# A transformer block with conditioned norms: the opening in another order

## Chip, core and metric
The kernel runs on one NeuronCore of a Trainium2 chip. The metric is the device time of one execution in microseconds. The core has five engines that run side by side, each through its own list of instructions in order: TensorE (PE), VectorE (DVE), ScalarE (ACT), GpSimd (POOL) and SyncE (SP, here only a queue for DMAs). They wait for each other by semaphores.

## The reference
128 sequences of 32 tokens and 128 features; one condition vector for each. 16 heads of 8 features, 512 hidden features.
```python
ada = (c @ W_ada + b_ada)[:, None, :]
shift1, scale1, gate1, shift2, scale2, gate2 = split(ada, 6)
h = layernorm(x) * (1 + scale1) + shift1
Q, K, V = h @ Wq + bq, h @ Wk + bk, h @ Wv + bv
attn_out = softmax(Q K^T / sqrt(8)) V @ Wo + bo      # per head
x = x + gate1 * attn_out
h = layernorm(x) * (1 + scale2) + shift2
x = x + gate2 * (gelu(h @ W1 + b1) @ W2 + b2)
```

## The kernel before
The tokens are cut into 8 blocks (NS) of 16 sequences, 512 columns each. A block is two "units" for attention: scores(n), less_max(n), exps(n), prob_transposes(n, j), values(n) and normalize_heads(n) with n = 2t and 2t+1 for block t. (A "pair" of blocks shares one set of buffers; a unit is sometimes called a pair, since it holds two groups of 128 tokens: the third pair is unit 2, the first half of block 1.) Then eight rounds of feed-forward follow.

The order is written out by hand, one list for each engine. `attend(t)` is one round of it: in it TensorE makes the queries and values of block t+1 and the keys of block t+2, scores(2t+1) and scores(2t+2). GpSimd's `normalize(u)` makes xn of block u, TensorE transposes it, VectorE's `scale_h(u)` multiplies by (1+scale), GpSimd's `shift(u)` adds the shift. From block 2 on, `high_of_h` and `low_of_h` split h in two parts and the products run on parts (`split_product`).

Scores need the keys expanded: in `kexp` each of 8 slots keeps the features of one head per half of the partitions and zeros elsewhere. For blocks 0 and 1 this is done by masking, one instruction for each slot and half block of 256 columns (ScalarE's `place_k`, L602; VectorE's L886 for four slots of the first). From block 2 on ScalarE's `mask_k(t)` (L611) writes two masked copies `kTm`, and SP's `expand_k(t)` (L206) copies them by eight DMAs to `kexp`; scores(2t) waits for all of them (`kexp_in`).

The opening is what stands before `attend(1)` in each list, and differs from the rounds. Block 0 comes in two halves and is normalized by VectorE and ScalarE. The conditions are products of W_ada with the transposed condition (`condition`, L459; an f32 product of TensorE is two passes); their bias, and the biases bk, bq, bv, are loaded as rows of `bias_rows[0]`, transposed by TensorE and added by VectorE in `take_conditions`. A second tile takes bo, b2 and b1. SP's list loads both halves of block 0, block 1, then these rows, blocks 2 and 3, the other rows, Wo, blocks 4 and 5. TensorE's clock has two levels, 1.2 and 2.4 GHz; the profile gives the granted one as 0.5 and 1.

## Time and profile before
| | us |
|---|---|
| median of 3 runs (179.81 to 181.96) | 179.9 |
| the profiled execution | 180.3 |
| its span | 178.5 |
| busy: PE, DVE, ACT, POOL | 155.9, 142.0, 115.7, 96.0 |

The span runs from the first to the last instruction; 1.8 us of the execution lie around it. Busy time of PE is 87% of the span: it is short of full in the first 40 us and in the feed-forward rounds. The page's strip of 40 slices of 4.5 us shows this for PE, one digit per tenth:
```profile
PE   1588568789999999999999999969999988979981
PEclk9999997999999999999999999999999999999996
```

### The profile page before, as it was taken

To read this page: it belongs to the slowest core of one execution; us is meant where nothing else is said; L and a number is where in the kernel's file an instruction comes from. 1 tells how busy PE (TensorE), PEld (TensorE's weight loads), DVE (VectorE), ACT (ScalarE), POOL (GpSimd) and SP (SyncE) were. 2 spreads that over 40 slices of the span, in tenths; PEclk is the share of its full clock that TensorE was granted. 3 is DMA by queue.
4 is the path that set the end of the run, shared out by engine and by line. 5 is a ranking of instruction groups with operands and counts; after the bars stand their busy time and mean duration, and the time that the engine had idled before them with its cause. 6 is when DMAs were issued, how large, how long until landed. Compare 5 with 4: busy or idle time off the path is not lost.

```text
span 178.5 us, 5340 instructions
## 1 busy us (share of the span) xinstructions
PE 155.9 (87%) x2121; PEld 116.3 (65%) x2121; DVE 142.0 (80%) x323; ACT 115.7 (65%) x188; POOL 96.0 (54%) x99
## 2 busy tenths in 40 slices
PE   1588568789999999999999999969999988979981
PEld 0354245467776868777767777755888866868750
DVE  3798975799989999999898999748897673937862
ACT  2248299386776664684656636397878595879940
POOL 7349935429059382380742906940298898955000
PEclk9999997999999999999999999999999999999996
DMA  5920171135462523535426120000020110102112
GB/s 150 306 60 0 44 203 60 33 68 92 85 103 51 95 47 72 94 61 93 66 69 96 37 59 2 6 4 0 0 59 4 59 57 1 59 0 62 59 59 59
DMA packets 13270, 11.29 MB, mean 63 GB/s; under 512 B 1711, under 2 KB 11198, under 8 KB 13246
## 3 DMA queue, kind: packets, MB, share of 16 engines
q1 hardware_dynamic: 12382, 10.30, 26.6%
q10 hardware_dynamic: 864, 0.66, 1.3%
q8 instruction: 17, 0.28, 0.6%
q14 instruction: 7, 0.06, 0.1%
HBM read 3.35 MB, written 2.10 MB: 31 GB/s over the span
## 4 chain that ended last, share of the span: by engine, by line
PE 59%; POOL 20%; ACT 8%; DVE 4%; issue 3%; DMA 2%; SPq 1%; ACTq 0%; POOLq 0%
PE ps_o L397 13%; PE ps_p L383 9%; PE ps_s L373 9%; POOL xn L275 4%; POOL rstd L253 4%; PE ps_b L415 4%; POOL hT L280 4%; POOL h_lo L284 4%; POOL xn L272 3%; PE ps_b L421 2%; ACT kexp L602 2%; ACT probT L633 2%; PE ps_q L334 2%; PE ps_q L336 2%; PE ps_q L335 2%
## 5 line engine op out<-in xcount | busy, mean ns | idle before, releaser
L280 POOL TENSOR_TENSOR hT<-hT,adaT 128x512 f32<-128x512 f32 x15 | 18.0, 1200 | 40.4 <-DVE hT L746 40.4
L633 ACT ACTIVATE probT<-ps_p 128x512 f32<-128x512 f32 x32 | 19.2, 599 | 29.6 <-PE ps_p L383 29.6
L802 DVE TENSOR_TENSOR hid_lo<-hid,hid_hi 128x512 fp32r<-128x512 f32 x32 | 23.6, 739 | 13.8 <-ACT hid L659 13.7
L397 PEld LDWEIGHTS ps_o<-vexp,probT 128*32 128x32 f32 x1024 | 23.5, 110 | 11.3 <-issue 7.9
L284 POOL TENSOR_TENSOR h_lo<-hT,h_hi 128x512 fp32r<-128x512 f32 x14 | 17.9, 1281 | 21.1 <-ACT h_hi L647 21.1
L397 PE MATMUL ps_o<-vexp,probT 128*32 128x36 f32 x1024 | 25.3, 199 | 2.7 <-ACT probT L633 2.7
L762 DVE TENSOR_REDUCE smax<-ps_s 128x32 f32<-128x1024 f32 x16 | 19.6, 1223 | 3.1 <-PE ps_s L373 3.0
L253 POOL TENSOR_TENSOR rstd<-var,minus_half 128x4 f32<-128x4 f32 (+1 forms) x17 | 18.0, 1059 | 5.7 <-DVE var L738 4.5
L383 PE MATMUL ps_p<-ident,prob 128*128 128x128 f32 x128 | 20.2, 280 | 0.7 <-ACT probT L633 0.7
L373 PE MATMUL ps_s<-kexp,qT 64*32 64x256 f32 x512 | 19.1, 410 | 1.7 <-DVE qT L891 1.7
L766 DVE TENSOR_TENSOR sdif<-ps_s,smax 128x1024 f32<-128x1024 f32 x16 | 19.6, 1224 | 0.6
L383 PEld LDWEIGHTS ps_p<-ident,prob 128*128 128x128 f32 x128 | 14.2, 140 | 8.8 <-issue 7.0
L627 ACT ACTIVATE prob<-sdif 128x1024 f32<-128x1024 f32 x16 | 16.9, 1058 | 1.8 <-DVE sdif L766 1.8
L275 POOL TENSOR_TENSOR xn<-xn,rstd 128x512 f32<-128x512 f32 x15 | 17.0, 1132 | 1.2
L272 POOL TENSOR_TENSOR xn<-x_sb,mv 128x512 f32<-128x512 f32 x15 | 16.3, 1083 | 0.0
L647 ACT ACTIVATE h_hi<-hT 128x512 fp32r<-128x512 f32 x14 | 8.9, 636 | 11.1 <-POOL hT L280 11.0
L726 DVE BATCH_NORM_STATS2 bn<-x_sb 128x6 f32<-128x128 f32 x64 | 14.2, 275 | 1.6 <-DMA x_sb<-in_x_dram 1.6
L373 PEld LDWEIGHTS ps_s<-kexp,qT 64*32 64x32 f32 x512 | 8.2, 112 | 5.9 <-DVE qT L891 2.7
L746 DVE TENSOR_TENSOR hT<-ps_x,adaT 128x512 f32<-128x512 f32 x15 | 10.2, 680 | 1.6 <-PE ps_x L328 1.6
L602 ACT ACTIVATE kexp<-ps_k,kbias,kmask 128x256 f32<-128x256 f32 x24 | 11.3, 609 | 0.0
L658 ACT ACTIVATE hid_hi<-ps_s,biasT 128x512 fp32r<-128x512 f32 x16 | 10.9, 683 | 0.2
L659 ACT ACTIVATE hid<-ps_s,biasT 128x512 f32<-128x512 f32 x16 | 11.0, 689 | 0.0
(150 smaller groups left out, 343.1 us busy)
## 6 DMA issues: line engine op xcount, KB each, us to landing
kexp<-kTm SPq DMA_DIRECT2D x48, 64.0 KB, 2.3
vexp<-vx SPq DMA_DIRECT2D x32, 72.0 KB, 2.0
...
```

The lines of the kernel that those rows point to most:

```text
L253: pool.tensor_tensor(rstd[:, c], var[:, c], minus_half[:, 0:c.stop - c.start], ALU.pow).then_inc(rstd_ready, 1)
L272: pool.tensor_tensor(xn3, x3, along_features(mv[:, c, 0]), ALU.subtract).then_inc(xn_sub, 1)
L275: pool.tensor_tensor(xn3, xn3, along_features(rstd[:, c]), ALU.mult).then_inc(xn_ready, 1)
L280: pool.tensor_tensor(h, h, ada(SHIFT2 if u >= NS else SHIFT1, u % NS), ALU.add).then_inc(h_ready, 1)
L284: pool.tensor_tensor(h_lo[u % 2][:, :], hT[u % 2][:, :], h_hi[u % 2][:, :], ALU.subtract).then_inc(hlo_ready, 1)
L373: last = nc.tensor.matmul(ps_s[b * N:(b + 1) * N, o:o + HR * N], qT[p][rows, q], kexp[p][rows, :, q], start=True, stop=True)
L383: last = nc.tensor.transpose(ps_p[:, g * P:(g + 1) * P], prob[n % 2][:, o:o + P], ident[:, :])
L397: last = nc.tensor.matmul(ps_o[b * N:(b + 1) * N, o:o + Q4 * VW], probT[n % 2][:, j, g * P + b * N:g * P + (b + 1) * N], vexp[p][:, :, ((n ...
L633: nc.scalar.activation(probT[n % 2][:, j, :], ps_p[:, :], ACT.Copy).then_inc(probT_ready, 1)
L762: nc.vector.tensor_reduce(smax[n % 2][:, :], heads, axis=AX.X, op=ALU.max).then_inc(max_ready, 1)
L766: nc.vector.tensor_tensor(pair_heads(sdif[n % 2]), heads, smax[n % 2][:, :].unsqueeze(2).to_broadcast([P, 2 * H, N]), ALU.subtract).then_i ...
L802: nc.vector.tensor_tensor(hid_lo[:, c, :], hid[:, c, :], hid_hi[:, c, :], ALU.subtract).then_inc(hid_lo_ready, 1)
```

## The change
It rewrites the opening. (1) The bias of the conditions comes in by a second product that adds to the first: a stationary tile of two rows, b_ada and a row with ones at the scales, times a moving tile of ones. The conditions are then copied, the first two by ScalarE. All other biases sit in one tile with one transpose; its six loads and that of b_ada stand ahead of x block 1 in SP's list. (2) TensorE runs 26 transposes of the identity into an unused bank, in groups of 10, 8, 4 and 4. (3) GpSimd does shift(1) behind the first cast of the weights. (4) VectorE takes four of the eight key pieces of block 1's first half, from a product of its own in another bank; ScalarE does four of its eight pieces of the second half later, in attend(1). (5) The lists of TensorE, ScalarE and VectorE are reordered: the first block's second half comes later, less_max(0) earlier, the later conditions behind the values of block 1, project_k(2) into attend(1), and mask_k(2) behind take_q(2).
```diff
@@ -56,11 +56,13 @@
 w2_sb = sb("w2_sb", [P, FC * D])
-bias_rows = [sb(f"bias_rows{i}", [P, P]) for i in range(2)]
-NB0, NB1 = 9, 2 + FC
-biasT = sb("biasT", [P, NB0 + NB1])
+bias_rows = sb("bias_rows", [P, P])
+NB = 5 + FC
+biasT = sb("biasT", [P, NB])
+ada_rows = sb("ada_rows", [2, 6 * D])
+ones2 = sb("ones2", [2, B])
 obias = sb("obias", [P, 1])
-ADA_B, Q_B, K_B, V_B, O_B, F2_B, F1_B = 0, 6, 7, 8, NB0, NB0 + 1, NB0 + 2
+K_B, Q_B, V_B, O_B, F2_B, F1_B = range(6)
 kmask = sb("kmask", [P, HR])
...
@@ -174,25 +176,23 @@
 
-    def load_row(i, src, r, n):
-        sp.dma_start(bias_rows[i][r:r + n, :], src.rearrange("(r p) -> r p", p=P)).then_inc(rows_in[i], 16)
+    def load_row(src, r, n):
+        sp.dma_start(bias_rows[r:r + n, :], src.rearrange("(r p) -> r p", p=P)).then_inc(rows_in, 16)
 
     for i in range(2):
         c, b = (FIRST, SECOND)[i], slice(i * BS // 2, (i + 1) * BS // 2)
         sp.dma_start(tokens(0)[:, c].rearrange("p (g d) -> p g d", g=SB // 2),
                      x[b].rearrange("(g b) q d -> (b q) g d", g=SB // 2)).then_inc(x0_in[i], 16)
+    sp.wait_ge(ada_rows_ready, 3)
+    sp.dma_start(ada_rows[0:1, :], b_ada.rearrange("(o d) -> o d", o=1)).then_inc(ada_rows_in, 16)
+    sp.wait_ge(rows_zero, 1)
+    for r, src in ((K_B, bk), (Q_B, bq), (V_B, bv), (O_B, bo), (F2_B, b2)):
+        load_row(src, r, 1)
+    load_row(b1, F1_B, FC)
     load_x(1)
-    sp.wait_ge(rows_zero, 2)
-    load_row(0, b_ada, ADA_B, 6)
-    load_row(0, bk, K_B, 1)
-    load_row(0, bq, Q_B, 1)
-    load_row(0, bv, V_B, 1)
     load_x(2)
     load_x(3)
-    load_row(1, bo, 0, 1)
-    load_row(1, b2, 1, 1)
-    load_row(1, b1, 2, FC)
-    sp.dma_start(wo_sb[:, :], Wo).then_inc(w_late_in, 16)
+    sp.dma_start(wo_sb[:, :], Wo).then_inc(wo_in, 16)
     load_x(4)
@@ -236,9 +236,13 @@
 def _(pool):
-    for i in range(2):
-        pool.memset(bias_rows[i][:, :], 0.0).then_inc(rows_zero, 1)
     pool.memset(zeros[:, :], 0.0).then_inc(zeros_ready, 1)
+    pool.memset(ada_rows[:, :], 0.0).then_inc(ada_rows_ready, 1)
+    pool.wait_ge(ada_rows_ready, 1)
+    for r in (SCALE1, SCALE2):
+        pool.memset(ada_rows[:, r * D:(r + 1) * D], 1.0).then_inc(ada_rows_ready, 1)
+    pool.memset(bias_rows[:, :], 0.0).then_inc(rows_zero, 1)
+    pool.memset(ones2[:, :], 1.0).then_inc(ones_ready, 1)
     pool.memset(ident[:, :], 0.0).then_inc(id_zero, 1)
@@ -290,10 +294,11 @@
         pool.tensor_copy(hi[:, :], whole[:, :]).then_inc(whi_ready, 1)
+        if i == 0:
+            shift(1)
         pool.wait_ge(whi_ready, i + 1)
         pool.tensor_tensor(lo[:, :], whole[:, :], hi[:, :], ALU.subtract).then_inc(wlo_ready, 1)
     normalize(2)
-    shift(1)
     pool.memset(vexp[1][:, :, :, :], 0.0).then_inc(vexp_zero, 1)
@@ -357,8 +362,8 @@
             pe.wait_ge(k0_act, n + 1)
-            if n == 0:
-                pe.wait_ge(k0_dve, 1)
+            if n % 2 == 0:
+                pe.wait_ge(k0_dve, t + 1)
         elif n % 2 == 0:
@@ -456,7 +461,13 @@
     def condition(r, bank):
-        return nc.tensor.matmul(bank, wada_sb[:, r * D:(r + 1) * D], condT[:, :], start=True, stop=True)
+        own = slice(r * D, (r + 1) * D)
+        nc.tensor.matmul(bank, wada_sb[:, own], condT[:, :], start=True, stop=False)
+        return nc.tensor.matmul(bank, ada_rows[:, own], ones2[:, :], start=False, stop=True)
+
+    def warm_up(count):
+        for _ in range(count):
+            nc.tensor.transpose(ps_k[:, 0:P], ident[:, :], ident[:, :])
 
@@ -465,24 +476,30 @@
     pe.wait_ge(id_ready, 1)
+    warm_up(10)
     pe.wait_ge(cond_in, 16)
     nc.tensor.transpose(ps_b[:, 0:P], cond_sb[:, :], ident[:, :]).then_inc(setupT_ready, 1)
-    pe.wait_ge(rows_in[0], 16 * 4)
-    nc.tensor.transpose(ps_p[:, 0:P], bias_rows[0][:, :], ident[:, :]).then_inc(setupT_ready, 1)
+    warm_up(8)
     pe.wait_ge(condT_ready, 1)
     pe.wait_ge(ada01_in, 16)
+    pe.wait_ge(ada_rows_in, 16)
+    pe.wait_ge(ones_ready, 1)
     condition(SHIFT1, ps_o[:, 0:B])
     condition(SCALE1, ps_o[:, B:2 * B]).then_inc(ada_ps, 1)
+    warm_up(4)
     pe.wait_ge(xn0a_ready, 1)
     first_transposes(ps_x, 0)
-    pe.wait_ge(xn0b_ready, 1)
-    pe.wait_ge(biasT_ready, 1)
-    first_transposes(ps_p, 1)
+    pe.wait_ge(rows_in, 16 * 6)
+    nc.tensor.transpose(ps_q[:, 0:P], bias_rows[:, :], ident[:, :]).then_inc(setupT_ready, 1)
+    warm_up(4)
     pe.wait_ge(wk_in, 16)
     pe.wait_ge(h0_ready, 1)
     product(ps_s[:, T:T + HALF], wk_sb, hT[0][:, FIRST], k0_ps)
     product(ps_s[:, 0:HALF], wk_sb, hT[0][:, FIRST], k0_ps)
+    pe.wait_ge(xn0b_ready, 1)
+    first_transposes(ps_p, 1)
     pe.wait_ge(wq_in, 16)
+    pe.wait_ge(biasT_ready, 1)
     product(ps_q[:, 0:HALF], wq_sb, hT[0][:, FIRST], q0_ps)
@@ -492,30 +509,27 @@
     scores(1)
+    prob_transposes(0, 0)
     pe.wait_ge(h_ready, 1)
+    product(ps_b[:, 0:HALF], wk_sb, hT[1][:, FIRST], k0_ps)
     pe.wait_ge(k0_act, 2)
     product(ps_k[:, :], wk_sb, hT[1][:, :], k_ps)
-    prob_transposes(0, 0)
-    pe.wait_ge(q_early, 2)
+    prob_transposes(0, 1)
     product(ps_q[:, :], wq_sb, hT[1][:, :], q_ps)
     xn_transposes(2)
-    prob_transposes(0, 1)
-    pe.wait_ge(ada25_in, 16)
-    for r in (GATE1, SHIFT2, SCALE2, GATE2):
-        last = condition(r, ps_b[:, (r - GATE1) * B:(r - GATE1 + 1) * B])
-    last.then_inc(ada_ps, 1)
     values(0)
     scores(2)
     pe.wait_ge(q_early, 3)
     product(ps_q[:, :], wv_sb, hT[1][:, :], v_ps)
+    pe.wait_ge(ada25_in, 16)
+    pe.wait_ge(k0_dve, 2)
+    for r in (GATE1, SHIFT2, SCALE2, GATE2):
+        last = condition(r, ps_b[:, (r - GATE1) * B:(r - GATE1 + 1) * B])
+    last.then_inc(ada_ps, 1)
+    pe.wait_ge(wo_in, 16)
     pe.wait_ge(ada_ready, 2)
-    pe.wait_ge(rows_in[1], 16 * 3)
-    nc.tensor.transpose(ps_b[:, 0:P], bias_rows[1][:, :], ident[:, :]).then_inc(setupT_ready, 1)
-    pe.wait_ge(w_late_in, 48)
-    pe.wait_ge(biasT_ready, 2)
     nc.tensor.matmul(ps_b[:, 0:1], wo_sb[:, :], biasT[:, V_B:V_B + 1],
                      start=True, stop=True).then_inc(obias_ps, 1)
-    project_k(2)
 
@@ -524,6 +538,8 @@
         prob_transposes(n - 1, 1)
+        if t == 1:
+            project_k(2)
         if t + 1 < NS:
@@ -592,16 +608,16 @@
     act.dma_start(wq_sb[:, :], Wq).then_inc(wq_in, 16)
-    act.dma_start(wv_in[:, :], Wv).then_inc(wv_raw_in, 16)
     act.wait_ge(zeros_ready, 1)
     nc.scalar.activation(prob[0][:, 0:1], zeros[:, :], ACT.Exp).then_inc(table_loaded, 1)
+    act.dma_start(wv_in[:, :], Wv).then_inc(wv_raw_in, 16)
     act.dma_start(wada_sb[:, 2 * D:6 * D], W_ada[:, 2 * D:6 * D]).then_inc(ada25_in, 16)
 
     def place_k(t, slots, src, c):
         for h in slots:
             last = nc.scalar.activation(kexp[t][:, h, c], src, ACT.Identity,
                                         scale=kmask[:, h:h + 1], bias=kbias[:, h:h + 1])
-        last.then_inc(k0_act, 1)
+        return last
 
@@ -658,8 +674,9 @@
 
-    act.wait_ge(setupT_ready, 1)
-    nc.scalar.activation(condT[:, :], ps_b[:, 0:P], ACT.Copy).then_inc(condT_ready, 1)
+    act.wait_ge(ada_ps, 1)
+    nc.scalar.activation(adaT[:, SHIFT1:GATE1, :].rearrange("p r b -> p (r b)"), ps_o[:, 0:2 * B],
+                         ACT.Copy).then_inc(ada_ready, 1)
     act.wait_ge(nmr_ready, 1)
@@ -668,27 +685,32 @@
     act.wait_ge(k0_ps, 2)
-    place_k(0, range(HR // 2, HR), ps_s[:, 0:HALF], FIRST)
+    place_k(0, range(HR // 2, HR), ps_s[:, 0:HALF], FIRST).then_inc(k0_act, 1)
+    act.wait_ge(q0_ps, 1)
+    nc.scalar.activation(qT[0][:, FIRST], ps_q[:, 0:HALF], ACT.Identity,
+                         bias=biasT[:, Q_B:Q_B + 1]).then_inc(q_early, 1)
     act.wait_ge(k0_ps, 3)
-    place_k(0, range(HR), ps_k[:, 0:HALF], SECOND)
+    place_k(0, range(HR), ps_k[:, 0:HALF], SECOND).then_inc(k0_act, 1)
     exps(0)
     take_probT(0, 0)
     act.wait_ge(k_ps, 1)
-    place_k(1, range(HR), ps_k[:, FIRST], FIRST)
+    place_k(1, range(HR // 2, HR), ps_k[:, FIRST], FIRST).then_inc(k0_act, 1)
     take_probT(0, 1)
     exps(1)
+    place_k(1, range(HR // 2), ps_k[:, SECOND], SECOND)
     high_of_h(2)
-    place_k(1, range(HR), ps_k[:, SECOND], SECOND)
 
     def attend(t):
         n = 2 * t
         take_probT(n - 1, 0)
         if t == 1:
-            mask_k(2)
+            place_k(1, range(HR // 2, HR), ps_k[:, SECOND], SECOND).then_inc(k0_act, 1)
         take_probT(n - 1, 1)
         exps(n)
         if t + 1 < NS:
             take_q(t + 1)
+        if t == 1:
+            mask_k(2)
         high_of_h(t + 2)
@@ -698,7 +720,7 @@
         if t == 1:
-            act.wait_ge(w_late_in, 48)
+            act.wait_ge(w_late_in, 32)
             high_of_weights(((w1_hi, w1_sb), (w2_hi, w2_sb)))
@@ -834,36 +856,15 @@
     first_stats(0)
-    first_stats(1)
+    dve.wait_ge(setupT_ready, 1)
+    nc.vector.tensor_copy(condT[:, :], ps_b[:, 0:P]).then_inc(condT_ready, 1)
     dve.wait_ge(rstd_ready, 1)
     for g in range(2):
         c = slice(g * D, (g + 1) * D)
         last = nc.vector.tensor_scalar(xn[0][:, c], x_sb[:, c], mv[:, g, 0:1], rstd[:, g:g + 1],
                                        ALU.subtract, ALU.mult)
     last.then_inc(xn0a_ready, 1)
-    dve.wait_ge(rstd_ready, 2)
-    nc.vector.scalar_tensor_tensor(nmr[:, :], mv[:, 2:4, 0], -1.0, rstd[:, 2:4],
-                                   ALU.mult, ALU.mult).then_inc(nmr_ready, 1)
-
-    dve.wait_ge(setupT_ready, 2)
-    nc.vector.tensor_copy(biasT[:, 0:NB0], ps_p[:, 0:NB0]).then_inc(biasT_ready, 1)
-    dve.wait_ge(biasT_ready, 1)
-    dve.wait_ge(kmask_ready, 2)
-    nc.vector.tensor_scalar(kbias[:, :], kmask[:, :], biasT[:, K_B:K_B + 1], None,
-                            ALU.mult).then_inc(kbias_ready, 1)
-    nc.vector.tensor_scalar(kbias2[:, :], kmask2[:, :], biasT[:, K_B:K_B + 1], None,
-                            ALU.mult).then_inc(kbias_ready, 1)
-
-    def take_conditions(r0, r1, bank, count):
-        dve.wait_ge(ada_ps, count)
-        for r in range(r0, r1):
-            last = nc.vector.tensor_scalar(adaT[:, r, :], bank[:, (r - r0) * B:(r - r0 + 1) * B],
-                                           biasT[:, ADA_B + r:ADA_B + r + 1],
-                                           1.0 if r in (SCALE1, SCALE2) else 0.0, ALU.add, ALU.add)
-        last.then_inc(ada_ready, 1)
-
-    take_conditions(SHIFT1, GATE1, ps_o, 1)
-    dve.wait_ge(ada_ready, 1)
+    first_stats(1)
 
@@ -875,44 +876,58 @@
 
+    def place_k(t, slots, src, c):
+        for h in slots:
+            last = nc.vector.tensor_scalar(kexp[t][:, h, c], src, kmask[:, h:h + 1], kbias[:, h:h + 1],
+                                           ALU.mult, ALU.add)
+        return last
+
+    dve.wait_ge(ada_ready, 1)
     first_h(ps_x, 0)
-    first_h(ps_p, 1)
+    dve.wait_ge(rstd_ready, 2)
+    nc.vector.scalar_tensor_tensor(nmr[:, :], mv[:, 2:4, 0], -1.0, rstd[:, 2:4],
+                                   ALU.mult, ALU.mult).then_inc(nmr_ready, 1)
+    dve.wait_ge(setupT_ready, 2)
+    nc.vector.tensor_copy(biasT[:, :], ps_q[:, 0:NB]).then_inc(biasT_ready, 1)
+    dve.wait_ge(biasT_ready, 1)
+    dve.wait_ge(kmask_ready, 2)
+    nc.vector.tensor_scalar(kbias[:, :], kmask[:, :], biasT[:, K_B:K_B + 1], None,
+                            ALU.mult).then_inc(kbias_ready, 1)
+    nc.vector.tensor_scalar(kbias2[:, :], kmask2[:, :], biasT[:, K_B:K_B + 1], None,
+                            ALU.mult).then_inc(kbias_ready, 1)
     stats_in(1)
-    finish_stats(1)
-
     dve.wait_ge(k0_ps, 1)
     dve.wait_ge(kbias_ready, 1)
-    for h in range(HR // 2):
-        last = nc.vector.tensor_scalar(kexp[0][:, h, FIRST], ps_s[:, T:T + HALF], kmask[:, h:h + 1],
-                                       kbias[:, h:h + 1], ALU.mult, ALU.add)
-    last.then_inc(k0_dve, 1)
+    place_k(0, range(2), ps_s[:, T:T + HALF], FIRST)
+    first_h(ps_p, 1)
+    place_k(0, range(2, HR // 2), ps_s[:, T:T + HALF], FIRST).then_inc(k0_dve, 1)
+    finish_stats(1)
+    less_max(0)
 
     def early_q(dst, src):
         nc.vector.tensor_scalar(dst, src, biasT[:, Q_B:Q_B + 1], None, ALU.add).then_inc(q_early, 1)
 
-    dve.wait_ge(q0_ps, 1)
-    early_q(qT[0][:, FIRST], ps_q[:, 0:HALF])
+    dve.wait_ge(q0_ps, 2)
+    dve.wait_ge(q_early, 1)
+    early_q(qT[0][:, SECOND], ps_b[:, 0:HALF])
+    v_blocks(0)
+    scale_h(1)
     stats_in(2)
     finish_stats(2)
-    less_max(0)
-    dve.wait_ge(q0_ps, 2)
-    early_q(qT[0][:, SECOND], ps_b[:, 0:HALF])
-    scale_h(1)
-    v_blocks(0)
     less_max(1)
+    dve.wait_ge(k0_ps, 4)
+    place_k(1, range(HR // 2), ps_b[:, 0:HALF], FIRST).then_inc(k0_dve, 1)
     dve.wait_ge(q_ps, 1)
     early_q(qT[1][:, :], ps_q[:, :])
     scale_h(2)
     stats_in(3)
     finish_stats(3)
-    take_conditions(GATE1, 6, ps_b, 2)
     normalize_heads(0)
+    v_blocks(1)
+    dve.wait_ge(ada_ps, 2)
+    nc.vector.tensor_copy(adaT[:, GATE1:6, :].rearrange("p r b -> p (r b)"), ps_b[:, :]).then_inc(ada_ready, 1)
     stats_in(4)
     finish_stats(4)
-    v_blocks(1)
-    dve.wait_ge(setupT_ready, 3)
-    nc.vector.tensor_copy(biasT[:, NB0:NB0 + NB1], ps_b[:, 0:NB1]).then_inc(biasT_ready, 1)
-    dve.wait_ge(biasT_ready, 2)
     dve.wait_ge(obias_ps, 1)
```

## Rows read from the trace of the kernel before
**Rows 1.** Stages: busy PE, PEld, DVE, ACT, POOL; then PE clock, DMA, GB/s.
```profile
40.00:60.00 20.00, 20.00 (x380) 15.06 (x364) 18.73 (x40) 13.62 (x21) 12.15 (x11) 1.00 0.46 82
```
**Rows 2.** Chain of waits, opening: start us, us, what.
```profile
3.32 2.85 DMA bias_rows<-in_L_cond_bv_dram
...
8.23 0.43 DVE hT L874
...
19.92 1.01 POOL hT L280
...
23.18 3.64 ACT kexp L602 x8
...
43.26 0.86 PE ps_b L415 x2
```
**Rows 3.** Timeline, POOL's fills: start us, us, engine, line, operation, tiles.
```profile
0.73 0.34 POOL L240 MEMSET bias_rows<- 128x128 f32 x2 [0.29 <-POOLq L998]
...
1.50 0.29 POOL L244 TENSOR_SCALAR_AFFINE_SELECT ident<-ident 128x128 f32<-128x128 f32 x1 [0.25 <-POOL ident L242]
...
1.95 2.04 POOL L249 MEMSET vexp<- 128x2304 f32 x1
...
4.44 0.71 POOL L253 TENSOR_TENSOR rstd<-var,minus_half 128x2 f32<-128x2 f32 x1 [0.45 <-DVE var L834]
```
**Rows 4.** Timeline of PE, passes of 128 columns early and later.
```profile
6.49 1.06 PE L459 MATMUL ps_o<-condT,wada_sb 128*128 128x128 f32 x4
...
24.11 1.06 PE L459 MATMUL ps_b<-condT,wada_sb 128*128 128x128 f32 x8
```
**Rows 5.** Timeline of PE around the two rises of its clock, and two stages.
```profile
11.09 1.06 PE L456 MATMUL ps_q<-hT,wq_sb 128*128 128x256 f32 x2
...
13.56 1.78 PE L373 MATMUL ps_s<-kexp,qT 64*32 64x256 f32 x32 [0.56 <-DVE qT L891]
...
15.28 0.70 PE L456 MATMUL ps_b<-hT,wq_sb 128*128 128x256 f32 x2
...
27.45 1.71 PE L397 MATMUL ps_o<-vexp,probT 128*32 128x36 f32 x64 [2.28 <-ACT probT L633]
...
28.00:30.00 2.00, 2.00 (x73) 1.51 (x75) 0.77 (x3) 2.00 (x6) 1.15 (x1) 0.67 0.06 14
30.00:32.00 2.00, 2.00 (x26) 0.67 (x11) 1.93 (x10) 2.00 (x6) 2.00 (x3) 0.50 0.00 0
```
**Rows 6.** Timeline of DVE and POOL, pieces of legs 2 and 3.
```profile
7.06 0.23 DVE L852 TENSOR_SCALAR kbias<-kmask,biasT 128x8 f32<-128x8 f32 x1
...
11.22 1.90 DVE L886 TENSOR_SCALAR kexp<-ps_s,kmask,kbias 128x256 f32<-128x256 f32 x4
...
14.84 0.46 POOL L294 TENSOR_TENSOR wk_lo<-wk_sb,wk_hi 128x128 fp32r<-128x128 f32 x1
...
16.79 1.01 POOL L253 TENSOR_TENSOR rstd<-var,minus_half 128x4 f32<-128x4 f32 x1
...
18.27 0.68 DVE L746 TENSOR_TENSOR hT<-ps_x,adaT 128x512 f32<-128x512 f32 x1
...
18.86 0.70 DVE L755 STREAM_TRANSPOSE vx<-ps_o 128x512 f32<-128x512 f32 x1
```
**Rows 7.** Timeline, all engines and SP's queue, stats 4 to scores(4).
```profile
34.13 0.86 DVE L726 BATCH_NORM_STATS2 bn<-x_sb 128x6 f32<-128x128 f32 x4
...
35.52 1.22 DVE L762 TENSOR_REDUCE smax<-ps_s 128x32 f32<-128x1024 f32 x1
...
35.72 1.44 ACT L611 ACTIVATE kTm<-ps_k,kbias,kmask 128x512 f32<-128x512 f32 x2
...
37.19 5.46 SPq L206 DMA_DIRECT2D kexp<-kTm  x8
...
38.03 1.06 ACT L627 ACTIVATE prob<-sdif 128x1024 f32<-128x1024 f32 x1 [0.39 <-DVE sdif L766]
...
39.00 0.67 ACT L618 ACTIVATE qT<-ps_q,biasT 128x512 f32<-128x512 f32 x1
...
40.77 0.66 PE L410 MATMUL ps_b<-ident,attn 128*128 128x128 f32 x4
...
44.47 1.45 ACT L611 ACTIVATE kTm<-ps_k,kbias,kmask 128x512 f32<-128x512 f32 x2 [0.28 <-DMA kexp<-kTm]
...
45.55 1.09 PE L373 MATMUL ps_s<-kexp,qT 64*32 64x256 f32 x32
```

More of the change, by code:

```diff
@@ L107, in dit_block @@
         x0_in = [sem(f"x0_in{i}") for i in range(2)]
-        (cond_in, ada01_in, ada25_in, wk_in, wq_in, wv_raw_in, w_late_in) = map(sem, (
-            "cond_in", "ada01_in", "ada25_in", "wk_in", "wq_in", "wv_raw_in", "w_late_in"))
-        rows_in = [sem(f"rows_in{i}") for i in range(2)]
-        (rows_zero, id_zero, id_ready, zeros_ready, vx_ones, vexp_zero, wv_ready) = map(sem, (
-            "rows_zero", "id_zero", "id_ready", "zeros_ready", "vx_ones", "vexp_zero", "wv_ready"))
+        (cond_in, ada01_in, ada25_in, wk_in, wq_in, wv_raw_in, wo_in, w_late_in) = map(sem, (
+            "cond_in", "ada01_in", "ada25_in", "wk_in", "wq_in", "wv_raw_in", "wo_in", "w_late_in"))
+        (rows_in, ada_rows_in, ada_rows_ready) = map(sem, ("rows_in", "ada_rows_in", "ada_rows_ready"))
+        (rows_zero, ones_ready, id_zero, id_ready, zeros_ready, vx_ones, vexp_zero, wv_ready) = map(sem, (
+            "rows_zero", "ones_ready", "id_zero", "id_ready", "zeros_ready", "vx_ones", "vexp_zero", "wv_ready"))
         (kmask_ready, kbias_ready, k0_dve, k0_act) = map(sem, (
```

## The prediction
> **What bounds the kernel now.** I read the busy time by stage first. From 40 to 100 us TensorE shows 20.00 us busy in 20.00 [rows 1]; that holds in the two stages not shown too. There is no gap in which a late start could be made up, so the change can only move the moment at which this full stretch begins, and what comes behind moves with it. The chain of waits says what that moment hangs on now [rows 2]. TensorE waits for the condition and key biases, which land at 6.17 (a 2.85 us piece); VectorE makes the first h at 8.23; GpSimd adds shift 1 at 19.92 to 20.93, behind normalize(2) and the split weights; then TensorE makes keys 1, and ScalarE places eight pieces of them in 3.64 us. All of this is in the opening that the change reorders. From 40 us on nothing is reordered.
>
> As the mark where both kernels are in step again I take the start of scores(4). Now it is at 45.55 [rows 7], right behind values(2), so TensorE is its bound. But it also needs the expanded keys of block 2. Their eight copies are issued from 37.19, and ScalarE's next mask (44.47) waits 0.28 us for the last to land: they take 7.3 us from the masked key, and have 1.1 us to spare. This second bound is what I think decides.
>
> **Leg 1, to the first h.** The bias wait goes: six rows move ahead of x block 1 on SP's queue, the condition bias comes in by a product. What is late next is TensorE's own list. GpSimd, before the identity, now also fills 768 columns on two partitions, waits for them, and fills two stretches of 128 and a small tile, with one bias tile less. A fill of 128 columns takes about 0.2 us, one of 2304 columns 2.04 us [rows 3], so by columns 768 take 0.7 us; were it paid by partitions, 0.2 us. I take 0.7, since both rows differ in columns alone, 0.25 for the wait, as ahead of the identity's select, and 0.35 for the rest: the identity is ready at 1.79 + 1.3 = 3.1 us (2.3 to 3.1). GpSimd's later fills, the vexp one (2.04 us) above all, shift by as much and put the first rstd at about 6.0 instead of 5.15. TensorE covers that.
> Behind the identity TensorE must run, in order: 10 fillers, the transpose of the condition, 8 fillers, eight passes of 128 columns for two conditions (four now, four more for the two-row bias product), 4 fillers, two transposes: 33 passes. At the low level (1.2 GHz) a pass comes every 0.21 us ((1.06 - 0.42)/3), at the high one every 0.112 us (1.06 less one of 0.275, over 7) [rows 4]. The bias product has two rows but the same 128 columns; between nothing and the full price I take the full one. That the opening is at the low level now shows in the durations, though the granted clock reads 1.00 before its first change: 256-column products are 0.85 us apart up to 13 us, and 0.70 us with everything at 15.28; scores(0) took 1.78 us, later ones 1.09 [rows 5, 7]. The level rose some 5 us after the products began at 9.26; after the drop at 28.7 it rose at about 32, 4.6 us after TensorE went back to work at 27.45. Fillers begun at 3.1 should so raise it at 7.7 to 9, say 8.3: 24.5 passes by then, 8.5 more at 0.112, and 0.2 for the last to drain: the first h can start at **9.4 us**, against 8.23 now. So the fillers stand ahead of real work. Bounds: 8.4 (identity at 2.3, rise at 6.9) and 10.3 (33 passes at 0.213, no rise). All weights and x halves are in by then, and the condition's copy on VectorE lies beside the fillers.
>
> **Leg 2, first h to shift 1**, counted from the first h's start. VectorE now runs nearly everything in one file [rows 6, 7]: first h, two operations of 0.42 with a wait between, 0.9; nmr, biasT and the key biases 0.65 (0.15 to 0.23 each); four statistics 0.85; two key pieces of 0.475, 0.95; second h 0.9; two pieces 0.95: scores(0) starts at 5.2. It takes 1.1 at the high level (6.3); less_max(0) 2.5 (8.8; a reduction and a subtraction, 35.52 to 38.0 in rows 7); q second half 0.5 (9.3), vx 0.7, scale 0.7 (10.7), and shift(1) on GpSimd 1.05: 11.75. Now it is 20.93 - 8.23 = 12.7. The gain is 0.95, less than the move looks: shift(1) no longer stands behind normalize(2), but scale_h(1) behind VectorE's file, which had ended at 18.95. ScalarE's eight pieces of the second half (about 4.9 to 8.6) end inside less_max(0).
>
> **Leg 3, shift 1 to the masked key of block 2.** GpSimd now does behind shift(1) what it did ahead of it: the rest of the weights, 14.84 to 16.79, 1.95, and normalize(2), 16.79 to 19.92, 3.13 [rows 2, 6]. xn(2) is ready at 16.85, its transposes at 17.3. All that is queued on TensorE behind this wait (values(0), scores(2), v 1, the conditions) stands for some 2 us. The division of the third pair's keys between VectorE (1.9) and ScalarE (1.9) is real, but is done by 16.1 and falls under this wait; that is where its gain goes. Then values(0) 1.5, scores(2) 1.0, v 1 0.9 (two passes of 512 columns, 0.86 in rows 2): 20.7. The four later conditions, now in idle time at 24.1 and eight passes, become sixteen on the path: 1.8, 22.5. VectorE copies 512 of their columns in 0.7 (nearest: scale of 128x512 from PSUM, 0.68): 23.2; stats 4, obias, stats 5 at 1.4 each pair of steps (34.13 to 35.52): 26.2; less_max(2) 2.5: 28.7. And here ScalarE's order bites: mask_k(2), now at 35.72 and ended at 37.16 ahead of exps(2) [rows 7], comes behind exps(2) 1.06 and take_q(2) 0.67, both of which need less_max(2): with 1.45 of its own it ends at **31.9**; now 37.16 - 8.23 = 28.9. SP issues the copies on that signal, and they land 7.3 later: 39.2.
> TensorE alone would get there sooner: transposes of attn behind less_max(2), scale, stats 6 and the heads (2.8 as now, 38.0 to 40.77), then 4.8 to scores(4) as now: 28.7 + 7.6 = 36.3. So the copies set it, with 2.9 us of TensorE idle in front of scores(4). project_k(2) moved to attend(1) costs nothing by itself; it ends some 3 us before ScalarE wants it.
>
> **Sum**: 9.4 + 39.2 = 48.6 against 45.55: +3.0 us. The profiled execution ran 180.3 us (span 178.5, 1.8 around it); with it 183.3. The median shown is 179.9, 0.4 lower: **182.9 us**. The small operations that come or go elsewhere (condT from ScalarE to VectorE, two condition evictions to one copy on ScalarE, q's first half to ScalarE) lie beside the fillers or under less_max(0).
>
> **Rivals.**
> A, the slow mechanism on the other side of 2%: the fillers do not raise the level. They are transposes; in the trace none stand alone long enough to tell (the rise near 15 us came after products and scores, [rows 5]). Then leg 1 ends at 10.3, and scores(0) costs 1.8 instead of 1.1: +0.9 +0.7 gives +4.6, 184.5 us. It decides if the level is still low at about 8 us. The Trainium skill, TensorE: Matmul & The Clock Gate, Part 4, holds that transposes do not count as TensorE being busy for the clock; by it this rival would be the forecast. I take 0.15: before 9.26 the trace shows too little work to speak for it.
> B, the copies are not last: VectorE's file is shorter than I add up, or the first h is at 8.4 to 8.7. By TensorE's order alone 8.7 + 36.3 = 45.0, -0.55; with another 1 us less in the file, or with stats taken in idle time, -1.5: 178.4 to 180.8 us. For it: many of my waits are a few tenths each, and sums of whole durations run high where neighbours overlap. Against: mask_k(2) behind exps(2) is in the order itself. 0.31.
> C, the level falls again in the opening. TensorE stood 2.3 us before 27.45 and ran at half clock from 28.7 to 32 (granted 0.67, 0.50) [rows 5]; ahead of xn(2) it stands 2.2 us again. Then scores(2), v 1 and sixteen condition passes run at the low level: +0.9, +0.7, +1.8 = 3.4: 186.3 us. It decides if that wait is over 2 us. 0.12.
> That the change does nothing is out: it lists other instructions on four engines.
>
> **Chances.** Main case 0.42 (own range 181.3 to 184.3: leg 1 from 1.0 earlier to 0.9 later, and about 0.5 either way for the sums), A 0.15, B 0.31, C 0.12. The range to hold 8 in 10 is 178.6 to 186.0. About 2%, 3.6 us, can be told from no change: slower lies above 183.5. A fifth of the main case, four fifths of A and nearly all of C: 0.31. Faster than 176.3 needs more than B gives: 0.04. Within: 0.65.
>
> **What would show it.** Right: first h near 9.4; scores(0) about 1.1 us long; shift(1) ending 11.7 behind the first h; TensorE waiting for xn(2); mask_k(2) ending about 32 behind; scores(4) released by the kexp copies near 48.6, with 2 to 3 us of idle. Wrong: scores(4) directly behind values(2), or the first h before 8.4. After that mark both kernels should take the same 134.7 us; if not, I missed a stage.

## The result
The changed kernel takes 186.49 us (median of 4 executions, 184.66 to 186.94) against 180.42 for the kernel before: 1.030 of it, 95% interval 1.020 to 1.041. The forecast was 182.9, 3.0 us over the 179.9 shown then; measured is 6.1 over the 180.4 that the kernel before has with one execution more. The range to hold 8 in 10 ended at 186.0 us, 0.5 below this median; counted from 180.42 instead of 179.9 it ends at 186.5, just at it. A loss of over 2% had been given 0.31, no clear change 0.65. The profiled execution took 186.94 us, span 185.2, mean granted clock 0.971. In all runs, executions over 1.5% above the fastest of their kernel count in the medians but not in the ratios.

The timeline of the changed kernel shows the steps in the order of the three legs (start us, us, engine, line, operation, tiles; idle before it and what ended it in brackets). L470 are fillers, L465 the products of a condition, L466 those with its bias, L378 scores, L402 values, L461 other f32 products, L388 transposes of the probabilities, L339 to L341 the split products, L618 ScalarE's key pieces, L627 mask_k. PEld is TensorE's weight load.
```profile
2.91 2.40 PE L470 MATMUL ps_k<-ident 128*128 128x128 f32 x10 [2.91 <-POOL ident L248]
...
7.01 0.39 PE L465 MATMUL ps_o<-condT,wada_sb 128*128 128x128 f32 x2
...
9.57 0.42 DVE L875 TENSOR_TENSOR hT<-ps_x,adaT 128x256 f32<-128x256 f32 x1 [2.10 <-PE ps_x L475]
...
14.52 1.10 PE L378 MATMUL ps_s<-kexp,qT 64*32 64x256 f32 x32 [0.30 <-DVE kexp L881]
...
19.87 1.05 POOL L284 TENSOR_TENSOR hT<-hT,adaT 128x512 f32<-128x512 f32 x1 [1.55 <-DVE hT L768]
...
26.03 0.66 PE L333 MATMUL ps_x<-ident,xn 128*128 128x128 f32 x4 [2.21 <-POOL xn L279]
...
26.61 1.98 PE L402 MATMUL ps_o<-vexp,probT 128*32 128x36 f32 x64
...
28.52 1.96 PE L378 MATMUL ps_s<-kexp,qT 64*32 64x256 f32 x32
...
30.41 1.36 PE L461 MATMUL ps_q<-hT,wv_sb 128*128 128x512 f32 x2
...
31.60 0.38 PE L465 MATMUL ps_b<-condT,wada_sb 128*128 128x128 f32 x2
...
31.91 0.29 PEld L466 LDWEIGHTS ps_b<-ones,ada_rows 2*128 2x128 f32 x2
31.92 0.48 PE L466 MATMUL ps_b<-ones,ada_rows 2*128 2x128 f32 x2
...
32.33 0.49 PE L465 MATMUL ps_b<-condT,wada_sb 128*128 128x128 f32 x2
...
34.41 0.48 PE L466 MATMUL ps_b<-ones,ada_rows 2*128 2x128 f32 x2
...
34.93 0.69 DVE L928 COPY adaT<-ps_b 128x512 f32<-128x512 f32 x1 [2.41 <-PE ps_b L466]
...
39.17 0.76 PE L339 MATMUL ps_k<-h_hi,wk_lo 128*128 128x512 f32 x1 [1.00 <-issue]
...
42.69 1.44 ACT L627 ACTIVATE kTm<-ps_k,kbias,kmask 128x512 f32<-128x512 f32 x2
...
44.16 5.58 SPq L206 DMA_DIRECT2D kexp<-kTm  x8
...
49.20 1.57 PE L402 MATMUL ps_o<-vexp,probT 128*32 128x36 f32 x64
...
51.59 1.45 ACT L627 ACTIVATE kTm<-ps_k,kbias,kmask 128x512 f32<-128x512 f32 x2 [2.29 <-DMA kexp<-kTm]
51.59 1.10 PE L378 MATMUL ps_s<-kexp,qT 64*32 64x256 f32 x32 [0.82 <-issue]
...
54.70 0.63 PE L388 MATMUL ps_p<-ident,prob 128*128 128x128 f32 x4 [0.55 <-ACT probT L649]
```
The mark, scores(4), moved from 45.55 [rows 7] to 51.59: 6.0 of the 6.6 us between the two profiled executions. The last to arrive is the set of key copies: ScalarE's next mask, which waits for it as well, starts in the same hundredth of a microsecond, after 2.29 us of waiting, and TensorE stood 0.82 us. Without the copies scores(4) could have started at 50.77, behind values(2), still 5.2 us later than before. Leg 1 ends 1.3 us later (9.57 against 8.23), but leg 2 gives that back: shift 1 ends at 20.92, as before (20.93). Between it and the masked key of block 2 lie 23.2 us (44.13), against 16.2 before (37.16): the loss is there.

Two things stand out in that stretch. Values(0) and scores(2) took 1.98 and 1.96 us (1.57 and 1.09 at the high level: values(2) at 49.20, and [rows 7]), and the granted clock was low twice (stages; columns as in [rows 1]):
```profile
24.00:26.00 2.00, 0.00 (x0) 0.00 (x0) 2.00 (x5) 2.00 (x5) 1.92 (x3) 1.00 1.06 303
26.00:28.00 2.00, 1.97 (x60) 1.81 (x62) 1.48 (x6) 1.74 (x4) 2.00 (x2) 0.87 0.60 182
28.00:30.00 2.00, 2.00 (x48) 1.11 (x43) 1.57 (x8) 0.63 (x1) 1.26 (x2) 0.50 0.03 9
30.00:32.00 2.00, 2.00 (x21) 0.97 (x5) 0.20 (x1) 0.00 (x0) 2.00 (x3) 0.77 0.00 0
38.00:40.00 2.00, 1.00 (x3) 0.76 (x3) 1.93 (x7) 1.56 (x4) 0.00 (x0) 0.50 0.00 0
```
The first of these low stretches is no part of the loss. The kernel before has it too (0.67 and 0.50 in [rows 5]): there 5.03 us lie between the start of values(0) at 27.45 and the first work behind v 1, here 4.99 (26.61 to 31.60). From the timeline of the kernel before, scores(2) and that work:
```profile
29.09 1.96 PE L373 MATMUL ps_s<-kexp,qT 64*32 64x256 f32 x32
...
32.48 0.27 PE L513 MATMUL ps_b<-ident,bias_rows 128*128 128x128 f32 x1
```
And the sixteen condition passes run from 31.60 to 34.89, 0.21 us apart on average, although the clock is back at 1.00 for the most part: in [rows 4] eight of them stand 0.112 us apart.

### The profile page after: what moved, and what is told of

It is laid out like the page before. It is cut to its first block, busy times and chain, and to the rows that moved or that the text cites. A ratio compares the mean times of both kernels' runs of the same rounds, so it can differ in the third digit from the quotient of the medians.

```text
span 185.2 us, 5416 instructions
## 1 busy us (share of the span) xinstructions
PE 163.7 (88%) x2160; PEld 123.2 (67%) x2160; DVE 142.3 (77%) x321; ACT 114.5 (62%) x185; POOL 96.9 (52%) x102
## 4 chain that ended last, share of the span: by engine, by line
PE 58%; POOL 19%; ACT 7%; DVE 6%; issue 4%; SPq 3%; DMA 1%; ACTq 0%; POOLq 0%; DVEq 0%
PE ps_o L402 11%; PE ps_p L388 8%; PE ps_s L378 8%; POOL hT L284 4%; POOL xn L279 4%; POOL h_lo L288 3%; POOL rstd L257 3%; PE ps_b L420 3%; POOL xn L276 3%; SPq L206 3%; PE ps_k L470 3%; PE ps_q L341 2%; PE ps_q L339 2%; PE ps_q L340 2%; PE ps_b L426 2%
## 5 line engine op out<-in xcount | busy, mean ns | idle before, releaser
L402 PEld LDWEIGHTS ps_o<-vexp,probT 128*32 128x32 f32 x1024 | 24.6, 114 | 8.8 <-issue 6.3
L402 PE MATMUL ps_o<-vexp,probT 128*32 128x36 f32 x1024 | 26.5, 204 | 0.0
L388 PE MATMUL ps_p<-ident,prob 128*128 128x128 f32 x128 | 20.4, 282 | 1.2 <-ACT probT L649 1.2
L388 PEld LDWEIGHTS ps_p<-ident,prob 128*128 128x128 f32 x128 | 14.1, 141 | 9.7 <-issue 7.7
L378 PE MATMUL ps_s<-kexp,qT 64*32 64x256 f32 x512 | 18.4, 398 | 1.1 <-issue 0.8
L333 PE MATMUL ps_x<-ident,xn 128*128 128x128 f32 x60 | 9.1, 274 | 3.2 <-POOL xn L279 3.2
L378 PEld LDWEIGHTS ps_s<-kexp,qT 64*32 64x32 f32 x512 | 8.2, 110 | 4.6 <-issue 1.3
```

Source lines behind the costliest of these rows:

```text
L378: last = nc.tensor.matmul(ps_s[b * N:(b + 1) * N, o:o + HR * N], qT[p][rows, q], kexp[p][rows, :, q], start=True, stop=True)
L388: last = nc.tensor.transpose(ps_p[:, g * P:(g + 1) * P], prob[n % 2][:, o:o + P], ident[:, :])
L402: last = nc.tensor.matmul(ps_o[b * N:(b + 1) * N, o:o + Q4 * VW], probT[n % 2][:, j, g * P + b * N:g * P + (b + 1) * N], vexp[p][:, :, ((n ...
```

## The experiments
Each is the changed kernel with one edit, or a sum of edits that had been tried. Times are medians; the ratio is to the kernel before on the same chip.

**Row count of the bias product.**
```diff
-ada_rows = sb("ada_rows", [2, 6 * D])
-ones2 = sb("ones2", [2, B])
+ada_rows = sb("ada_rows", [P, 6 * D])
+ones2 = sb("ones2", [P, B])
```
The fill with ones stays on the first two rows of `ada_rows`; the other 126 are zero.


> The tile of the condition bias and the tile of ones get 128 rows (126 of them zero in the bias tile) instead of 2, so that every condition pass has the same 128 rows; all else as in the changed kernel. Theory (passes of 128 and of 2 rows in turn cannot overlap their weight loads, 0.21 us each at the high level): the sixteen later passes fall from 3.3 to 1.8 us, the first eight from 1.65 to about 0.9, the masked key of block 2 and with it scores(4) come 1.5 to 2.2 us sooner, time 184.5 to 185.5. Rival (the sixteen passes are dear because of the clock or the two-row product itself): passes stay at 0.21, time as the changed kernel, 186.5.


Measured: 182.67 us, ratio 1.010 (1.005 to 1.014), 3.8 us less than the changed kernel. Timeline, then a stage:
```profile
25.63 0.66 PE L333 MATMUL ps_x<-ident,xn 128*128 128x128 f32 x4 [2.20 <-POOL xn L279]
...
29.70 0.38 PE L465 MATMUL ps_b<-condT,wada_sb 128*128 128x128 f32 x2
29.81 0.30 PEld L466 LDWEIGHTS ps_b<-ones,ada_rows 128*128 128x128 f32 x2
29.92 0.39 PE L466 MATMUL ps_b<-ones,ada_rows 128*128 128x128 f32 x2
...
31.26 0.39 PE L466 MATMUL ps_b<-ones,ada_rows 128*128 128x128 f32 x2
...
31.69 0.69 DVE L928 COPY adaT<-ps_b 128x512 f32<-128x512 f32 x1 [1.07 <-PE ps_b L466]
...
47.42 1.45 ACT L627 ACTIVATE kTm<-ps_k,kbias,kmask 128x512 f32<-128x512 f32 x2 [3.43 <-DMA kexp<-kTm]
47.43 1.10 PE L378 MATMUL ps_s<-kexp,qT 64*32 64x256 f32 x32 [1.48 <-issue]
...
28.00:30.00 2.00, 2.00 (x37) 1.05 (x22) 1.31 (x8) 0.63 (x1) 1.26 (x2) 1.00 0.04 8
```
The passes fall to 0.11 us; with 64 times the rows they cost half. The gain is twice what was expected. Of the 4.16 us by which the mark moves (51.59 to 47.43), 0.40 come from leg 1 (first h at 9.17); 1.50 lie between the transposes of xn(2) and the first of the sixteen passes (4.07 us instead of 5.57), where the clock stays at 1.00 instead of 0.50; 1.34 are the passes themselves (29.70 to 31.65 against 31.60 to 34.89); 0.26 lie between them and the masked key; and 0.66 are the key copies, which land 6.8 us behind the masked key (40.63) instead of 7.5. That last part may be chance: the same copies took 7.6 us in the padded kernel without fillers (below), with the masked key at 40.62. TensorE's idle ahead of xn(2), 2.2 us, is the same in both, only 0.4 us earlier, so why the first fall went is not shown by this run.

**Is it the two rows, or the change between neighbours?** With the rows padded, eight products of two rows alone (16 passes) stand in the wait for xn(2):
```diff
+pe.wait_ge(h_scaled, 1)
+for _ in range(8):
+    nc.tensor.matmul(ps_x[:, 0:B], ada_rows[0:2, 0:D], ones2[0:2, :], start=True, stop=True)
 xn_transposes(2)
```


> Bias tiles of 128 rows, and in TensorE's wait for xn(2) eight products of two rows each (16 passes of 128 columns, nothing else between them) into the free bank; the conditions stay at 128 rows. Theory 1 (it is the change of row count between neighbours that keeps a weight load from running ahead): the 16 passes stand 0.11 us apart, 1.8 us in all. Theory 2 (a pass of two rows is itself dear): 0.21 us apart, 3.3 us in all, and xn(2)'s transposes come 1 us later. The time otherwise as the padded kernel, 182.7 (theory 1) or up to 1 us more (theory 2).


Measured, PE's timeline (one execution, 183.31 us):
```profile
23.86 2.05 PE L521 MATMUL ps_x<-ones,ada_rows 2*128 2x128 f32 x16
```
(2.05 - 0.275) / 15 = 0.118 us apart. Theory 1 holds: a pass of two rows costs what one of 128 does; the change between neighbours is dear. The timelines give its price. In the changed kernel a pair of passes of one kind comes every 0.416 us (31.92, 32.33), in the padded one every 0.224 (29.70, 29.92). The difference, 0.19 us, is the length of one weight load (0.19 in both profiles). In the changed kernel the load at a change starts together with its pass (31.91 and 31.92), in the padded one a pass earlier (29.81 and 29.92): at each change one load does not run beside the pass ahead. Seven changes lie among the sixteen passes, which makes the 1.34 us.

**ScalarE's order.** mask_k(2) ahead of exps(2) again:
```diff
 take_probT(n - 1, 1)
+if t == 1:
+    mask_k(2)
 exps(n)
 if t + 1 < NS:
     take_q(t + 1)
-if t == 1:
-    mask_k(2)
```


> mask_k(2) stands ahead of exps(2) and take_q(2) again; all else as in the changed kernel. Theory (the eight key copies are the last to arrive at scores(4), and ScalarE's order sets when they start): masked key at about 42.3 instead of 44.1, scores(4) about 1.9 us sooner, time 184.6. Rival (TensorE's own order would be as late, since exps(2) then ends 1.4 us later and its transposes with it): less than 0.5 us.


Measured: 185.14 us, ratio 1.021 (1.014 to 1.027). The mask starts at 40.74 and ends at 42.19, the copies land by 50.16, and scores(4) starts at 50.60: 1.0 us sooner. Only half of the 1.9 expected: the masked key is 1.94 us sooner, but the copies take 8.0 us instead of 7.5, and TensorE's own order ends 0.4 us behind them, the clock being low from 37 to 44.
```profile
40.74 1.45 ACT L627 ACTIVATE kTm<-ps_k,kbias,kmask 128x512 f32<-128x512 f32 x2 [1.27 <-PE ps_k L341]
...
50.16 1.45 ACT L627 ACTIVATE kTm<-ps_k,kbias,kmask 128x512 f32<-128x512 f32 x2 [0.98 <-DMA kexp<-kTm]
...
50.60 1.09 PE L378 MATMUL ps_s<-kexp,qT 64*32 64x256 f32 x32
```

**Both together**, padded rows and that order, run twice:


> Bias tiles of 128 rows, and mask_k(2) ahead of exps(2) again. Theory (with the conditions at their right price, what is left of the loss is the wait for the key copies, 1.48 us of idle ahead of scores(4)): masked key at about 38.3 instead of 40.6, scores(4) behind values(2) at about 46.0 with no wait, time 1.3 to 1.6 us under the padded kernel's 182.7, so about 181.2, level with the kernel before. Rival (the rest of the loss is elsewhere): 182.3 or more.

> The kernel with bias tiles of 128 rows and mask_k(2) ahead of exps(2) once more, for an undisturbed profile. Theory: masked key at about 38.3, the copies landed at 45.1 to 45.6, scores(4) directly behind values(2) at about 46.0, time 181 to 182. Rival (something else holds scores(4)): an idle of 1 us or more ahead of it.


Measured: 181.71 (ratio 1.003, 0.999 to 1.006) and 181.25 us (1.001, 0.997 to 1.004): level with the kernel before. The first one's profile is of an execution of 221.09 us with a mean granted clock of 0.665; this is the second one's timeline:
```profile
36.91 1.45 ACT L627 ACTIVATE kTm<-ps_k,kbias,kmask 128x512 f32<-128x512 f32 x2 [0.57 <-PE ps_k L341]
...
45.98 1.10 PE L378 MATMUL ps_s<-kexp,qT 64*32 64x256 f32 x32 [0.68 <-issue]
```
The masked key is ready at 38.36, as expected, and the mark moves by 1.45 us; but the copies, here 7.6 us from it, still leave TensorE 0.68 us idle, where none was expected.

**The deferred key pieces** back into the opening, on top of that:
```diff
 high_of_h(2)
+place_k(1, range(HR // 2, HR), ps_k[:, SECOND], SECOND).then_inc(k0_act, 1)
...
 take_probT(n - 1, 0)
-if t == 1:
-    place_k(1, range(HR // 2, HR), ps_k[:, SECOND], SECOND).then_inc(k0_act, 1)
```


> As pad_mask_again, and ScalarE's last four key pieces of block 1 stand in the opening again, behind high_of_h(2), where ScalarE idled 4.2 us. Theory (put into attend(1) they delay project_k(2), which waited 1.1 us for them, and through it values(1) and all behind): project_k(2) starts at about 34.8 instead of 35.9, scores(4) 1 us sooner, time 180.2 to 181. Rival (VectorE's file up to less_max(2) is the bound of scores(3), so the deferral costs nothing): within 0.4 us of pad_mask_again.


Measured: 179.97 us, ratio 0.990 (0.983 to 0.996). Against the changed kernel that is 6.5 us less. Against the kernel before it is 1% less, under the 2% that can be told, and not in the profiled executions: 180.34 us against 180.3, both with a span of 178.5.
```profile
34.79 0.48 PE L339 MATMUL ps_k<-h_hi,wk_lo 128*128 128x512 f32 x1
...
35.77 1.45 ACT L627 ACTIVATE kTm<-ps_k,kbias,kmask 128x512 f32<-128x512 f32 x2
...
45.42 1.09 PE L378 MATMUL ps_s<-kexp,qT 64*32 64x256 f32 x32
```
project_k(2) starts 1.15 us sooner (34.79 against 35.94), the mask too, and scores(4) stands directly behind values(2), no longer behind the copies. The mark itself gains 0.56 us, short of the 1 expected. The median gains 1.3, the span 1.1: the other half lies behind the mark, where TensorE no longer waits 0.55 us for ScalarE's copy of the probabilities (at 49.09 in the sum of the two, as at 54.70 in the changed kernel).

**The later conditions in TensorE's wait**, first on the changed kernel (the extra key product goes to bank ps_o to free ps_b), then on the last one:
```diff
-product(ps_b[:, 0:HALF], wk_sb, hT[1][:, FIRST], k0_ps)
+product(ps_o[:, 0:HALF], wk_sb, hT[1][:, FIRST], k0_ps)
...
 product(ps_q[:, :], wq_sb, hT[1][:, :], q_ps)
+pe.wait_ge(ada25_in, 16)
+pe.wait_ge(q_early, 2)
+for r in (GATE1, SHIFT2, SCALE2, GATE2):
+    last = condition(r, ps_b[:, (r - GATE1) * B:(r - GATE1 + 1) * B])
+last.then_inc(ada_ps, 1)
 xn_transposes(2)
+pe.wait_ge(k0_dve, 2)
 values(0)
...
```
The same conditions go from their place behind v 1, and VectorE reads its four key pieces from ps_o.


> The four later conditions (two-row bias tile as in the changed kernel) go into TensorE's wait for xn(2): the extra key product uses the bank ps_o instead of ps_b, and the conditions stand between q 1 and the transposes of xn(2). Theory (they cost because they stand on the path, and the wait of 2.2 us ahead of them covers most of them): TensorE busy from 24 to 26, no fall of the clock at 27, transposes of xn(2) at about 27.0 instead of 26.0, adaT no longer waited for, scores(4) 3 to 4 us sooner, time 182.5 to 183.5. Rival (the clock falls all the same, or VectorE's file is the bound): less than 1.5 us sooner.

> As pad_mask_place, and the four later conditions in TensorE's wait for xn(2). Theory (the conditions leave the path, VectorE no longer waits for them): less_max(2) starts about 1.5 us sooner, scores(4) near 44.5, against 45.55 in the kernel before; time 179.2 to 180.2, as fast as the kernel before or 0.5 us faster. Rival (xn(3) from GpSimd at 33.7 is then the bound): scores(4) moves by under 0.5 us against pad_mask_place.


Measured: 183.90 us (ratio 1.016, 1.009 to 1.022), 2.6 less than the changed kernel, and scores(4) at 48.91, 2.7 us sooner where 3 to 4 were expected. The clock half of the theory fell: TensorE had no idle, and the clock still went down at 27. With 128 rows in the same place (the second kernel) it did not. Stages of the first, then one of the second:
```profile
24.00:26.00 2.00, 2.00 (x11) 1.43 (x10) 2.00 (x5) 2.00 (x5) 1.92 (x3) 1.00 1.20 292
26.00:28.00 2.00, 2.00 (x23) 1.56 (x23) 0.63 (x2) 1.74 (x4) 1.92 (x1) 0.87 0.62 201
28.00:30.00 2.00, 2.00 (x66) 1.92 (x69) 1.58 (x10) 0.58 (x1) 1.05 (x1) 0.50 0.01 2
```
```profile
28.00:30.00 2.00, 2.00 (x34) 0.65 (x27) 1.36 (x7) 1.28 (x3) 1.26 (x2) 1.00 0.06 13
```
The second took 180.25 us (0.993, 0.990 to 0.997), no better than without this edit (179.97). VectorE's less_max(2) starts 1.3 us sooner, near the 1.5 expected, but the rival had the mark right: TensorE waits 1.52 us for xn(3), and the mark moves 0.22 us to 45.20, held by the copies (8.1 us from the masked key, 0.97 us of idle). Behind it the wait of 0.55 us for ScalarE is back, which takes more than the 0.22. What leaves the path here gives nothing back while GpSimd and the copies keep their times.

**Fillers in the wait for xn(2)**, 20 of them, behind a wait for `h_scaled`:


> 20 more fillers (transposes of the identity into the free bank) while TensorE waits for xn(2), between q 1 and its transposes; all else as in the changed kernel. Theory (the wait lets the clock fall at about 27.5 us, which costs values(0), scores(2) and v 1 some 1.7 us): granted clock 1.00 from 24 to 36, conditions start 1.2 to 1.7 us sooner, time about 185. Rival (the clock falls all the same, or the time is taken by other waits): no change or up to 0.3 us slower.


Measured: 186.60 us (ratio 1.022, 1.015 to 1.029); executions of 184.77, 185.34, 187.87 and 188.03. The two short ones are 1.1 and 1.7 us under the changed kernel's median, but the intervals overlap: whether the fillers gain here is open. The profiled execution is the one of 187.87: its clock rose only near 15 us instead of at 7, with the same list of instructions up to there, and all of it is some 2.4 us late. But the level did hold across the spot: the granted clock is 1.00 from 24 to 32, and scores(2) took 1.09 us. It fell at 36, behind the condition passes.

**No fillers at all**, with two rows and with 128:


> All 26 fillers left out; all else as in the changed kernel. Theory 1 (they stand ahead of real work and lose more than the clock gives): the first h starts at about 7.0 instead of 9.6, scores(0) takes 1.8 us instead of 1.1, shift 1 ends 1.5 to 2 us sooner and so does everything, time 184.6 to 185.2. Theory 2 (the high level in the opening is worth more than they cost): shift 1 ends no sooner, time 186.5 or more.

> Bias tiles of 128 rows and no fillers. Theory (the fillers only stand ahead of real work, and without them the two-row passes at the low level, 0.36 us each, ate what was won; with 128 rows these take 0.21): first h at about 7.6 instead of 9.2, scores(0) perhaps 1.8 us long, shift 1 ends 0.8 to 1.5 us sooner, time 181.3 to 182. Rival (the early level is worth what the fillers cost): shift 1 no sooner, time 182.7 or more, or the clock falls later as it did without fillers: 184 to 186.


Measured: 186.53 us (ratio 1.030, 1.025 to 1.036) and 183.94 (1.017, 1.011 to 1.022). The first h comes at 8.86 and 7.78, and yet shift 1 ends at 20.80 and 20.49, against 20.92 with the fillers and 20.52 in the padded kernel. Timeline of the second:
```profile
6.18 0.63 PE L465 MATMUL ps_o<-condT,wada_sb 128*128 128x128 f32 x2
6.60 0.64 PE L466 MATMUL ps_o<-ones,ada_rows 128*128 128x128 f32 x2
...
13.54 1.62 PE L378 MATMUL ps_s<-kexp,qT 64*32 64x256 f32 x32
```
So the fillers cost and give the same 0.7 to 1.4 us in the opening: no gain, no loss. The padded kernel without them is 1.3 us slower, and that is lost at the mark and behind it: scores(4) waits 2.33 us for the copies (7.6 us instead of 6.8 from a masked key at the same 40.6), the clock falls to 0.50 at 49, and scores(4) takes 1.51 us. That this comes of leaving out fillers 40 us earlier isn't shown. At the low level with two rows, a condition pass cost 0.36 us (5.17 to 6.61 for four), with 128 rows 0.21.

**Shift(1) behind normalize(2) again**, padded rows:


> Bias tiles of 128 rows, and shift(1) behind normalize(2) again, as in the kernel before. Theory (putting the shift ahead only moves GpSimd's 5.1 us of weights and normalize(2) behind it, and TensorE's wait from h 1 to xn(2)): h 1 is ready at about 23.9 instead of 20.5, its products and keys start 3.4 us later; placing by VectorE and ScalarE then lies on the path again: scores(2) 1 to 2 us later, time 183.7 to 184.7. Rival (the place of the shift does not matter): within 0.4 us of 182.7.


Measured: 187.37 us (ratio 1.035, 1.030 to 1.040), 4.7 us worse than the padded kernel.
```profile
20.96 1.01 POOL L257 TENSOR_TENSOR rstd<-var,minus_half 128x4 f32<-128x4 f32 x1 [0.84 <-DVE var L759]
...
24.06 1.05 POOL L284 TENSOR_TENSOR hT<-hT,adaT 128x512 f32<-128x512 f32 x1
...
25.16 1.22 PE L460 MATMUL ps_b<-hT,wk_sb 128*128 128x256 f32 x2 [5.05 <-POOL hT L284]
```
h 1 is ready at 25.1 instead of 20.5, TensorE stands 5.05 us, and the clock falls at 25. The products start 4.6 us later, not 3.4, and the loss is larger than the 1 to 2 us expected.

## Why the forecast came out as it did
The sign and the place were right: TensorE is full behind the mark, the mark moved, and the key copies set it. The size was half (3.0 against 6.0 at the mark). The 3.0 us missing there are leg 1 (0.2), the way from the first h to the masked key (2.7) and the copies (7.5 instead of 7.3).
- *Leg 1, 9.4 us*: 9.57. Identity 2.9 (3.1), fill of 768 columns 0.73 us (0.7). But the level rose by 7.0, not 8.3, and what that gained the condition passes took back: eight in 1.64 us instead of 0.9.
- *Rival A, fillers don't raise the level*: false. At 7.01 two passes stand 0.11 us apart, after 4.1 us of transposes and nothing else. The Trainium skill, TensorE: Matmul & The Clock Gate, Part 4, holds that transposes do not count as busy; the trace disagrees. In nine profiles with fillers the passes reach 0.11 us by 9 us, without fillers only at 13 to 15 (the kernel before: 15). But it is not certain in each execution (the profile with the filled gap rose at 15).
- *Leg 2, 11.75 us*: 11.35, with scores(0) at 1.10. I called the moved shift's gain small. Against the kernel before it is; within the new order its place is worth 4.7 us, since normalize(2) now waits for late statistics.
- *Leg 3, to the masked key 31.9 us behind the first h*: 34.6. xn(2) and the wait of 2.2 us came as said. **Two terms failed. The first is the sixteen condition passes: 1.8 us forecast, 3.3 measured.** "Two rows but the same 128 columns; I take the full one" was right for a pass alone (0.118) and wrong for passes between 128-row ones; the full price was set as the upper bound, and it was the lower. Padding removed it. **The second is values(0) to v 1: 3.4 us forecast at the high level, 5.0 measured,** with the clock at 0.50 for most of it. The 28.9 us of the kernel before, with which the 31.9 are compared, hold this low stretch; the main case let it go without a reason.
- *Rival C, the clock falls again*, 0.12: it happened, at 27, and once more at 37. It cost 1.6 us in values(0) to v 1, as priced (0.9 and 0.7), but the level was back before the condition passes, whose 1.8 us of C did not come. That its 186.3 us lies by the measured 186.5 is luck: the row count filled the place.
- *2.9 us of TensorE idle in front of scores(4)*: 0.82. With the clock low from 37 to 44, values(1) took 2.51 us instead of 1.58, and TensorE's own order came to 50.77, 41.2 us behind the first h instead of 36.3. The copies were last by less than a microsecond; in the padded kernel it was 1.48.
- *Rival B, the copies are not last*: false here, true (45.42, with no wait) in the kernel with all three repairs.
- *"project_k(2) moved costs nothing by itself"*: wrong. It waits for the last deferred key pieces (1.00 us), which read its bank, and I had not followed that wait. Putting them back gave 1.15 us at project_k(2) and 0.56 at the mark.
- *mask_k(2) behind exps(2)*: right; undone, it brought the masked key 1.94 us sooner, against 1.73 for the two operations, and the mark 1.0 us, and 1.45 with the rows padded.
- *The same 134.7 us behind the mark*: 135.35. At 54.70 TensorE waits 0.55 us for ScalarE, whose mask_k(3) comes late behind the copies; where the mask stands ahead of the mark again (44.89 against 45.42, all three repairs) this wait is gone.

In all: of the 6.0 us at the mark, 4.2 went with the padding (1.7 of it counted in passes, 1.5 in the first low stretch, 0.7 in the copies), 1.45 with ScalarE's order, and 0.56 with the key pieces; that is 6.2, and leaves the mark 0.13 us ahead of the kernel before. Each step is read from one profiled execution, and the copies vary by more than half a microsecond in them. That the low stretch goes with the padding is what the profiles show; why it does is open.
